# Fewer held blocks of second features, deeper raw and split rings, in a two-layer graph network

**Trace summary.** The page is one execution under the profiler, slowest core; times in us unless marked ns, Lnnn a source line. Parts: engine busy times, 40 slices in busy tenths (PEclk is TensorE's granted clock), DMA queues, the critical chain, the costliest instruction groups (busy, mean ns, idle before and its releaser), DMA issues.

```text
span 2282.7 us, 32521 instructions
## 1 busy us (share of the span) xinstructions
PE 2234.7 (98%) x10117; PEld 1799.9 (79%) x10117; DVE 2040.7 (89%) x3050; ACT 1646.2 (72%) x1930; POOL 991.5 (43%) x554
## 2 busy tenths in 40 slices
PE   7899999999999999999999999999999999999998
PEld 4566777787788888787888888888897888888887
DVE  7999999899999999879888787878779999899998
ACT  6666666677887877766767676666668777777776
POOL 6665776685556556555454454545430000000000
PEclk9999999999999999999999999999999999999999
DMA  9888888777787777666676666667699999999997
GB/s 383 326 302 312 284 288 305 266 281 270 275 270 267 262 246 259 226 228 224 221 252 212 213 221 201 226 200 232 190 360 365 406 399 392 398 395 397 385 382 282
DMA packets 196653, 662.20 MB, mean 290 GB/s; under 512 B 22576, under 2 KB 23520, under 8 KB 196480
## 3 DMA queue, kind: packets, MB, share of 16 engines
q1 hardware_dynamic: 175808, 620.25, 76.2%
q10 hardware_dynamic: 18144, 31.74, 3.9%
q0 software_dynamic: 2528, 8.14, 0.9%
HBM read 641.94 MB, written 16.01 MB: 288 GB/s over the span
## 4 chain that ended last, share of the span: by engine, by line
PE 76%; DVE 10%; issue 6%; DMA 3%; ACT 2%; POOL 1%; SPq 0%; ACTq 0%; DVEq 0%; POOLq 0%
PE z L885 47%; PE z L892 24%; DVE acc L775 4%; DMA adj<-in_adj_main 3%; DVE adj_low L757 2%; PE z L876 2%; POOL adj_low L425 1%; ACT ps_high L542 1%; PE ps_x L942 1%; ACT adj_high L535 1%; DVE x L720 1%; PE ps_x L907 1%; PE ps_x L929 1%; PE ps_x L927 1%; PE ps_x L928 1%
## 5 line engine op out<-in xcount | busy, mean ns | idle before, releaser
L535 ACT ACTIVATE adj_high<-adj 128x1024 fp32r<-128x1024 f32 (+1 forms) x1116 | 1134.8, 1037 | 321.9 <-PE z L885 98.7
L425 POOL TENSOR_TENSOR adj_low<-adj,adj_high 128x1024 fp32r<-128x1024 f32 (+1 forms) x373 | 876.0, 2355 | 668.5 <-ACT adj_high L535 652.6
L775 DVE TENSOR_TENSOR acc<-acc,adj 128x512 f32<-128x512 f32 (+1 forms) x1492 | 905.3, 674 | 2.2
L885 PE MATMUL z<-adj_high,h_high 128*128 128x512 f32 (+1 forms) x1688 | 668.2, 397 | 18.7 <-POOL h_low L418 9.3
L885 PE MATMUL z<-adj_high,h_low 128*128 128x512 f32 (+1 forms) x1688 | 648.5, 385 | 0.0
L892 PE MATMUL z<-adj_low,h_high 128*128 128x512 f32 (+1 forms) x1688 | 517.1, 388 | 14.3 <-POOL adj_low L425 8.1
L757 DVE TENSOR_TENSOR adj_low<-adj,ps_high 128x1024 fp32r<-128x1024 f32 (+2 forms) x351 | 404.5, 1152 | 138.6 <-ACT ps_high L542 91.3
L757 DVE TENSOR_TENSOR adj_low<-adj,adj_high 128x1024 fp32r<-128x1024 f32 (+1 forms) x412 | 485.7, 1212 | 36.5 <-ACT adj_high L535 26.1
L885 PE MATMUL z<-adj_high,s_high 128*128 128x512 f32 (+1 forms) x1280 | 492.2, 385 | 1.2 <-ACT r_t L566 1.2
L885 PE MATMUL z<-adj_high,s_low 128*128 128x512 f32 (+1 forms) x1280 | 490.6, 384 | 0.0
L542 ACT ACTIVATE ps_high<-adj 128x1024 fp32r<-128x1024 f32 (+2 forms) x351 | 341.1, 972 | 169.8 <-DVE adj_low L757 122.2
(11 more groups left out here) (82 smaller groups left out, 990.3 us busy)
## 6 DMA issues: line engine op xcount, KB each, us to landing
adj<-in_adj_main SPq DMA_DIRECT2D x1146, 512.0 KB, 5.2
adj<-in_adj_rest SPq DMA_DIRECT2D x46, 272.0 KB, 3.7
x_in<-in_x ACTq DMA_DIRECT2D x40, 256.0 KB, 5.2
x_dram<-x ACTq DMA_DIRECT2D x20, 256.0 KB, 2.9
out_dram<-normed POOLq DMA_DIRECT2D x19, 256.0 KB, 5.6
part_dram<-part ACTq DMA_DIRECT2D x18, 256.0 KB, 2.2
room<-x_dram ACTq DMA_DIRECT2D x14, 256.0 KB, 5.8
room<-part_dram ACTq DMA_DIRECT2D x13, 256.0 KB, 5.4
```

The costliest lines, as they stand in the source:

```text
L425: pool.tensor_tensor(low(t), raw(t), high(t).bitcast(F32), ALU.subtract).then_inc(pool_lows, 1)
L535: act.activation(high(t), raw(t), ACT.Copy).then_inc(highs_made, 1)
L775: dve.tensor_tensor(acc[:, at], acc[:, at], raw(t)[:, at], ALU.add).then_inc(row_sums, 1)
L885: last = pe.matmul(z[:, 0:w], chunk(features[k], first + i)[0:t.rows, :], high(t)[:, i * w:(i + 1) * w], start=starts and i == 0 and k == ...
```

**Old kernel.**

- Time, median of 3 (lowest, highest): 2288.42 us (2287.3, 2289.92)
- Profiled execution, its time and its span: 2284.52 us, 2282.7 us
- Busy: PE, DVE, ACT, POOL: 2234.7, 2040.7, 1646.2, 991.5 us
- PE busy in the first 114 us: 94.03 us
- HBM read, written: 641.94 MB, 16.01 MB
- Adjacency loads of 512 KB, of 272 KB: 1146, 46
- DMA rate in the 40 slices of the span: 190 to 383 GB/s up to slice 29, 282 to 406 from slice 30 on

**Computes.**

```
h  = relu(layernorm(x))                                   # x 10000 x 128, adj 10000 x 10000, float32
x1 = x + relu(adj @ (items @ Wi.T + bi) + h @ Wu.T + bu)
h2 = relu(layernorm(x1));  s = h2 @ W.T + b
A  = adj + I;  d = rowsum(A) ** -0.5
out = x1 + d[:, None] * (A @ (d[:, None] * s))
```

**Modification.** Only constants are changed. `HELD` goes from 16 to 12, `RAW` from 7 to 9, `RING` from 4 to 5. With that the first pass gives layer two for min(b, 12) column blocks of row block b instead of min(b, 16): 22 blocks, 44 units, are taken out of it and loaded and split again in the second pass. Seven blocks of s go by way of DRAM instead of three, and `BACK` has seven entries. Counted by `known(b)`, the second pass has 476 units, not 432. The memory freed by the second features (4 blocks x 2 parts x 2 KB per partition) is what two raw tiles and one tile in each split ring take. The rooms that hold the partial sums and x1 for the second pass become fewer: 7 and 8 instead of 13 and 14.

```diff
 UNIT = 2 * BLOCK
-RAW = 7
-RING = 4
-HELD = 16
+RAW = 9
+RING = 5
+HELD = 12
 AHEAD_OF_LOADS = 6
...
 NATIVE_ORDER = list(range(18, 10, -1))
-BACK = (7, 17, 27)
+BACK = (4, 7, 10, 13, 16, 19, 25)
 SCRATCH = 1024
```

**Outcome.** Faster: a run takes 1.2% less time than it did.

The changed kernel takes 2261.69 us (median of 4, 2260.9 to 2262.46) against 2288.19 us (median of 4, 2287.3 to 2289.92): a ratio of 0.9883, 95% interval 0.9866 to 0.99. The profiled execution took 2262.46 us, with a span of 2260.7 us, 22.0 us less than the 2282.7 us of before.

The account below looks back on a forecast made before the run. The prediction took TensorE to set the time nearly everywhere, busy 2234.7 of 2282.7 us, with only idle time to gain. Its terms, -13 + 2.7 + 2 + 1 = -7 us, gave 2281 us, range 2266 to 2298.

Parts of the forecast that it names:

- the rings' gain: Nine raw tiles and rings of five take back about 13 of 28 us of TensorE's idle time.
- the smaller hold at +5.7: Costs set against the rings: 2.7 us blocks taken back, 2 us row blocks 13 to 18, 1 us reloads.
- too few raw tiles in flight: Over VectorE's bursts, ScalarE waits for loads, 24.1 us in all, while the DMA share is only 0.81.
- the moved work cancels: 44 units, 60 us of layer two, leave the first pass and return in the second, if TensorE binds in both.
- 28 us of TensorE's idle time: Idle time outside the first 114 us, mostly where VectorE is nearly full and around 1026 to 1140 us; about 13 recoverable.
- the 2 us that the prediction charged: Row blocks 13 to 18: less layer-two work to cover the same VectorE work, put at 2 us.
- Four further blocks taken back: Start of the second pass: four more 128x512 subtractions on VectorE, 0.67 us each, 2.7 us.
- More reloads in the second pass: Second pass, DMA share already 1.01: more reloads of x1 and partial sums cost about 1 us.
- The rival: Second-pass DMA has no room, 12 late loads cost 8 us, rings give 2 us: near 2300 us; slower 0.28.

**Why the prediction was wrong: the rings were priced at 13 us and were worth 30.8.**

**The main cause, as measured.** The kernel went from 2288.19 to 2261.69 us because of the deeper rings, and in spite of the smaller hold. The smaller hold with seven raw tiles and rings of four took 2292.45 us, 0.3% more than the kernel before (2285.8 us beside it). Nine raw tiles took 14.4 us off that (2278.06), a fifth tile in the rings of high and low parts another 16.4 (2261.69). With the fifth tile alone the kernel took 2276.09 us, so each part is worth about the same with or without the other (differences between separate sets of runs are good to about 2 us). The 16 KB per partition that four blocks of second features had held are worth 30.8 us as ring tiles; given up alone, they cost 4 to 7 us. No run has deeper rings with sixteen held blocks.

**The step that failed: the size of the rings' gain.** The sum put the deeper rings at -13 us and the smaller hold at +5.7. With the old rings the smaller hold cost 4 to 7 us, near the charge; the rings gave 30.8 us (28.6 between the two traces), not 13. The mechanism that the prediction named, too few raw tiles in flight, is worth about what it was given: the two raw tiles alone took 14.4 us off (12.2 to 13.4 between the traces). But the 13 us was meant for both rings and was only put as a share of TensorE's idle time, so that the raw tiles alone came out near it is in part luck. What had no price at all is the other half, the fifth tile of the split rings and its 16.4 us: a wait of TensorE for ScalarE's copy at each change of row block, described below.

**Right: the moved work cancels.** The prediction had 44 units of layer two leave the first pass and come back in the second at 1.36 us for six matmuls. Row blocks 13 to 19 became 52.2 us shorter, the second pass 50.3 us longer, 3.1 us of saving at its very end included. The moved work itself is nearer 55 than the 60 us of the prediction, since 8 of the 44 units have 272 columns and not 512; as it stands on both sides, nothing hangs on that.

**Idle time understated the gain.** The prediction took 28 us of TensorE's idle time outside the first 114 us as what can be gained. In row blocks 1 to 7 TensorE's idle time fell by 9.9 us, but the stretch became 15.6 us shorter; row blocks 1 to 12, which do the same work in both kernels, gave 20.1 us. Busy time by stretch, the kernel before, with 14.9 us idle (stretch, length, busy time with instruction count of PE, PEld, DVE, ACT and POOL, clock, DMA share, GB/s):

```profile
84.10:609.30 525.20, 510.33 (x2145) 378.86 (x2146) 502.48 (x852) 360.15 (x446) 349.94 (x178) 1.00 0.82 288
```

and the kernel after, with 5.0 us idle:

```profile
84.00:593.60 509.60, 504.60 (x2144) 379.36 (x2145) 495.17 (x852) 358.00 (x444) 350.58 (x178) 1.00 0.83 297
```

For the same matmuls TensorE is "busy" 5.7 us longer before. About 1.6 us of that is a clock drop at 452 us, which the kernel after did not have. The rest is hidden stalls: a 512-column matmul is drawn 0.39 us long but the next one can start 0.227 us after it, so each stall hides about 0.16 us under the bar, and one shorter than that hides wholly. The Trainium skill, page "Perfetto Trace Analysis", section "Identifying the Most-Contended Engine", says that the matmul busy share is not a good measure of how close a kernel is to roofline, because pipelined instructions look smaller in the trace. This trace agrees that the measure misleads, with the 5.7 us, but here the bars look larger, 0.39 us for a distance of 0.227.

**Right in kind: what the raw tiles do.** The prediction read ScalarE's waits for loads at a DMA share of 0.81 as too few tiles in flight. It counted 24.1 us of them from 114 to 456 us; the same view has a second line of 21.9 us for ScalarE's other roundings, so they were nearly twice that. In row blocks 1 to 7 these waits are 64 us with seven raw tiles in the kernel before, 65 and 73 with seven and the smaller hold (rings of four, of five), and 7 and 12 us with nine. The time of these row blocks is 525.2, 522.3 and 522.1 us with seven, 513.2 and 509.6 with nine. The DMA had room there: 288 GB/s before and 297 after, where the second pass reaches 399 to 405.

**Missed: a wait at every change of row block.** ScalarE rounds three units of the next row block before it copies the finished sum out of its bank, and TensorE waits for the copy. With rings of four the copy came 1.3 us after TensorE's last two matmuls had started; with five it comes 0.1 us before. In the trace of the kernel before this was 12.0 us of TensorE's idle time in all, which the prediction put no price on; after, it is 2.8 us. With the smaller hold and the old rings it is 15.5 us; the raw tiles alone bring that to 12.2, the fifth tile alone to 8.3. The raw tiles take it away in the early row blocks, the fifth tile in the later ones. The waits for the copy (line 566, `r_t`) in row blocks 13 to 18 of the smaller hold, first with rings of four:

```profile
PEld z L885 <- ACT r_t L566: 11.2, 6, 2.5
PE z L885 <- ACT r_t L566: 8.7, 6, 2.1
```

and with rings of five, the kernel after:

```profile
PEld z L885 <- ACT r_t L566: 3.0, 6, 1.1
...
PE z L885 <- ACT r_t L566: 0.7, 1, 0.7
```

The smaller hold makes this wait worse: before, row blocks 16 to 18 took 101.4 us each and TensorE had no idle time in them; with the smaller hold and rings of four the row blocks 14 to 17 took 1.35 us each more than with five. The six from 13 to 18 cost 553.1 - 544.0 = 9.1 us, against the 2 us that the prediction charged. With rings of five nothing is left of the charge: 593.6 - 544.0 = 49.6 us are saved where 36 units at 1.36 us are 49.0.

Why the fifth tile helps is read from the traces: with rings of four ScalarE waited 25.5 us in row blocks 13 to 18 until TensorE had used a high part, twice per row block, and with five never, so that at the copy it was 1.37 us further ahead of TensorE. And the wait, 1.37 us longer with rings of four than with five, matches the 1.35 us of the row block. Moving the copy before the third unit, with rings of four, took TensorE's wait for it away and still made the kernel slower, 2344.37 against 2278.06 us, because VectorE then waits 3.9 us for that third unit, TensorE up to 1.9 us for VectorE, and TensorE's clock drops 14 times, about 1.6 us each time. So it is the fifth tile that pays, and the order of the program at this point is tight from both sides.

**The costs: near in sum, one of them wrong.** With the smaller hold and the old rings, each can be read beside the kernel before. Four further blocks taken back were charged 2.7 us at the start of the second pass; that stretch (its row block 0) went from 63.8 to 66.2 us. More reloads in the second pass were charged 1 us; the rest of it took 1.5 us more than the moved work (56.5 against 55). Row blocks 13 to 18 were charged 2 us for VectorE and lost 9.1 against rings of five, to the wait above and one clock drop. Against that stand 3.1 us at the output's end, which wasn't in the sum (the order in which row block 18 is finished accounts for 1.1 us, the rest stays open), and 4.5 us in row blocks 1 to 12, where that kernel does the same as the one before; 3.2 of them are the two clock drops of the kernel before. With the deeper rings all three went: 62.2 us instead of 63.8 at the start of the second pass, 55.1 us more in the rest of it, just the moved work, at 399 to 405 GB/s, and 90.8 us per row block.

**The rival** (slower, near 2300 us) needed rings worth 2 us and a full DMA. The smaller hold without deeper rings was indeed slower, but at 2292.45 us; the rings were worth 30.8 us and the DMA kept up.

**What to carry to other kernels.**

When on-chip memory is taken from one use and given to another, price both against the same traces, and look for waits at the seams (here the change of row block) and not only in the steady part: here a ring one tile too short cost 1.4 us of waiting at each of them. Count the time between starts of matmuls of equal work, not the idle time: in row blocks 1 to 7 the idle time fell by 9.9 us and the stretch by 15.6. Here a smaller cache of results was a loss by itself (0.3%) and, with deeper rings in its place, a gain of 1.2%.

**What the hardware showed that was not expected.**

At some of the stalls near a change of row block the granted clock fell. In the kernel before, TensorE stood idle 2.08 us to 949.14 us, and 1.5 us after it had started again it ran at half clock. The two windows, from 948 to 956 us and, inside it, from 951 to 954 us:

```profile
948.00:956.00 8.00, 6.86 (x23) 5.49 (x24) 7.46 (x20) 5.47 (x8) 3.43 (x4) 0.79 0.56 202
951.00:954.00 3.00, 3.00 (x8) 2.30 (x7) 3.00 (x8) 2.96 (x4) 2.39 (x1) 0.50 0.60 203
```

Three of TensorE's matmuls in the same kernel there (start us, us, engine, line):

```profile
951.03 0.63 PE L885 MATMUL z<-adj_high,h_low 128*128 128x512 f32 x1
951.46 0.63 PE L885 MATMUL z<-adj_high,h_high 128*128 128x512 f32 x1
951.88 0.63 PE L885 MATMUL z<-adj_high,h_low 128*128 128x512 f32 x1
```

A granted clock of 0.50 is the lower of the two levels, 1.2 GHz; the starts lie 0.43 us apart, not 0.227. Eight matmuls at 0.2 us more each make about 1.6 us, most of the stall over again, and all of it counts as busy. The Trainium skill, page "TensorE: Matmul & The Clock Gate", section "Wait — 56ns, not 53.3ns?", gives a start-to-start of 426.7 ns for 512 columns at the lower clock; the trace agrees. At the higher clock it gives 215.7 ns, where 227 are measured here. Not each such stall brought the drop on. Behind the start-up, the kernel before has five stalls of over 2 us between two starts (2.1 to 2.5) and two drops; the smaller hold with old rings three and one, with nine raw tiles and rings of four two and two, with seven and rings of five two and none; the changed kernel has neither. The kernel with the copy moved has 17, of 2.2 to 4.4 us, and 14 drops. Stalls of 1.5 us over the usual distance of starts, which the smaller hold with rings of four has at the start of row blocks 14 to 18, brought none. Every drop begins within 2.3 us of the end of one of these stalls. So the drops look like a cost of the stalls on top of their idle time; no run holds the one fixed and changes the other.
